# Attention block of a graph network: VectorE masks three in four tiles of the second pass, ScalarE copies values and the turned mask out of PSUM

## The diff under test

`VECTOR_MASKED` goes from four to six of every eight tiles of the second pass, so that TensorE adds the mask only for the last tile of every four. The copies of the value projection (64 of 128x512) and of the turned mask (32 of 128x1024 in 16 bits) out of PSUM go from VectorE to ScalarE; ScalarE takes the value copy ahead of the second pass's exponential of its slot, and the turned mask behind it, in the slot of the turn. The sums of exponentials lose their second buffer, and the logarithm is written to `c_all`, which gives the semaphore waits `ln_done` and `c_lo_done` in ScalarE's stream. The three bias columns and the constant -0.5 share one tensor, the variance is updated in place, and the 16-bit identity is read as every second 16-bit word of the 32-bit one.

```diff
--- before.py
+++ after.py
@@ -32,7 +32,7 @@
 LN_EPS = 1e-5
 STACK = 96
 P_RING = 8
-VECTOR_MASKED = (1, 3, 5, 7)
+VECTOR_MASKED = (0, 1, 2, 4, 5, 6)
 
 
 TILES = ([("o", t) for t in range(4)]
@@ -91,20 +91,17 @@
         part_hi = sb("part_hi", [P, 2, S], F32R)
         part_lo = sb("part_lo", [P, 2, S], F32R)
         y_tile = sb("y_tile", [P, 2, D], F32)
-        bq_col = sb("bq_col", [P, NT], F32)
-        bk_col = sb("bk_col", [P, NT], F32)
-        bv_col = sb("bv_col", [P, NT], F32)
+        cols = sb("cols", [P, 3 * NT + 1], F32)
+        bq_col, bk_col, bv_col = (cols[:, NT * i:NT * i + NT] for i in range(3))
+        minus_half = cols[:, 3 * NT:3 * NT + 1]
         bo_row = sb("bo_row", [P, D], F32)
         ident = sb("ident", [P, P], F32)
-        ident_b = sb("ident_b", [P, P], BF16)
-        minus_half = sb("minus_half", [P, 1], F32)
+        ident_b = ident[:].bitcast(BF16).rearrange("p (q two) -> p q two", two=2)[:, :, 1]
         stats = sb("stats", [P, 6], F32)
         mean_var = sb("mean_var", [P, 2, 2], F32)
-        var_eps = sb("var_eps", [P, 2, 1], F32)
         rstd = sb("rstd", [P, 2, 1], F32)
         neg_max = sb("neg_max", [P, 2, 16], F32)
-        exp_sum = sb("exp_sum", [P, 2, 16], F32)
-        ln_sum = sb("ln_sum", [P, 16], F32)
+        exp_sum = sb("exp_sum", [P, 16], F32)
         c_all = sb("c_all", [P, 16], F32)
         c_parts = sb("c_parts", [P, 2, 16], F32R)
         c_rows = sb("c_rows", [32, P], F32R)
@@ -257,9 +254,9 @@
             load_weight("q", Wq)
             load_weight("k", Wk)
             with nc.allow_non_contiguous_dma(reason="three bias vectors, once"):
-                sp.dma_start(bq_col[:], bq.rearrange("(t p) -> p t", p=P)).then_inc(small_in, 16)
-                sp.dma_start(bk_col[:], bk.rearrange("(t p) -> p t", p=P)).then_inc(small_in, 16)
-                sp.dma_start(bv_col[:], bv.rearrange("(t p) -> p t", p=P)).then_inc(small_in, 16)
+                sp.dma_start(bq_col, bq.rearrange("(t p) -> p t", p=P)).then_inc(small_in, 16)
+                sp.dma_start(bk_col, bk.rearrange("(t p) -> p t", p=P)).then_inc(small_in, 16)
+                sp.dma_start(bv_col, bv.rearrange("(t p) -> p t", p=P)).then_inc(small_in, 16)
             sp.dma_start(bo_row[:], bo.rearrange("(a d) -> a d", a=1).to_broadcast([P, D])).then_inc(small_in, 16)
             blocks(step, first=0)
             for s in y_out:
@@ -268,21 +265,19 @@
         @block.gpsimd
         def _(pool):
             nc.gpsimd.memset(ident[:], 0.0).then_inc(ident_done, 1)
-            nc.gpsimd.memset(minus_half[:], -0.5).then_inc(ident_done, 1)
+            nc.gpsimd.memset(minus_half, -0.5).then_inc(ident_done, 1)
             pool.wait_ge(ident_done, 2)
             nc.gpsimd.affine_select(out=ident[:], in_=ident[:], compare_op=ALU.not_equal, fill=1.0, base=0,
                                     pattern=[[-1, P]], channel_multiplier=1).then_inc(ident_done, 1)
-            pool.wait_ge(ident_done, 3)
-            nc.gpsimd.tensor_copy(ident_b[:], ident[:]).then_inc(ident_done, 1)
 
             def form_rstd(b, t):
 
                 if have(b):
                     pool.wait_ge(aggr_done, due(4 * b + t + 1))
-                    nc.gpsimd.tensor_scalar(var_eps[:, t % 2, :], mean_var[:, t % 2, 1:2], LN_EPS, None, ALU.add
+                    nc.gpsimd.tensor_scalar(mean_var[:, t % 2, 1:2], mean_var[:, t % 2, 1:2], LN_EPS, None, ALU.add
                                             ).then_inc(var_done, 1)
                     pool.wait_ge(var_done, due(4 * b + t + 1))
-                    nc.gpsimd.tensor_tensor(rstd[:, t % 2, :], var_eps[:, t % 2, :], minus_half[:], ALU.pow
+                    nc.gpsimd.tensor_tensor(rstd[:, t % 2, :], mean_var[:, t % 2, 1:2], minus_half, ALU.pow
                                             ).then_inc(rstd_done, 1)
 
             def add_bo(b, t):
@@ -345,14 +340,16 @@
                         g, qt, j = n // 16, n % 16 // 4, n % 4
                         col = 4 * j + qt
                         act.wait_ge(masked_max, due(64 * b + n + 1))
+                        if n % 16 == 0:
+                            act.wait_ge(ln_done, due(4 * b + g))
                         item = bank1(("s", (u - 1) % SLOTS))
                         nc.scalar.activation(item, item, ACT.Exp, scale=-1.0,
                                              bias=neg_max[:, g % 2, col:col + 1],
-                                             accum_out=exp_sum[:, g % 2, col:col + 1]).then_inc(exp1_done, 1)
+                                             accum_out=exp_sum[:, col:col + 1]).then_inc(exp1_done, 1)
                         if n % 16 == 15:
                             act.wait_ge(exp1_done, due(64 * b + n + 1))
-                            act.wait_ge(c_sum_done, due(4 * b + g))
-                            nc.scalar.activation(ln_sum[:], exp_sum[:, g % 2, :], ACT.Ln).then_inc(ln_done, 1)
+                            act.wait_ge(c_lo_done, due(4 * b + g))
+                            nc.scalar.activation(c_all[:], exp_sum[:], ACT.Ln).then_inc(ln_done, 1)
                     if u in O_HI_AT and have(k - 1):
                         g = O_HI_AT[u]
                         act.wait_ge(pv_done, due(16 * (k - 1) + 4 * g + 4))
@@ -369,6 +366,10 @@
                             wait_stack_loaded(*((b, i - 2) if i >= 2 else (b - 1, i + 6)))
                             bias = (bq_col if kind == "q" else bk_col)[:, n:n + 1]
                             nc.scalar.activation(part_hi[:, i % 2, :], psP[:, T % 2, :], ACT.Identity, bias=bias).then_inc(qk_hi_done, 1)
+                        elif kind == "v" and have(b):
+                            act.wait_ge(qkv_done, due(12 * b + QKV_TILES.index((kind, n)) + 1))
+                            act.wait_ge(pv_done, due(16 * (b - 1)))
+                            nc.scalar.activation(v_sb[:, parity, n, :], psP[:, T % 2, :], ACT.Identity).then_inc(v_done, 1)
                     b, n = pass2(k, u)
                     if have(b):
 
@@ -388,6 +389,13 @@
                                 act.wait_ge(qkv_done, due(12 * k))
                             nc.scalar.activation(hT_hi[:, :, P * n:P * n + P], bank1((kind, n, rel)).rearrange("p (t q) -> p t q", q=P),
                                                  ACT.Relu).then_inc(h_hi_done, 1)
+                        if kind == "m" and have(k):
+                            act.wait_ge(m_turned, due(2 * k + n + 1))
+                            act.wait_ge(scores2, due(64 * (k - 1) + 48 + 8 * n + 8))
+
+                            act.wait_ge(probs_masked, due(MASKED_ALL * (k - 1) + masked_before(48 + 8 * n + 8)))
+                            nc.scalar.activation(bias_k[:, 2 * n:2 * n + 2, :], bank1((kind, n, rel)).bitcast(BF16).rearrange("p (t q) -> p t q", q=S),
+                                                 ACT.Identity).then_inc(m_done, 1)
 
             blocks(step)
 
@@ -428,7 +436,7 @@
             def form_c(b, g):
 
                 dve.wait_ge(ln_done, due(4 * b + g + 1))
-                nc.vector.tensor_tensor(c_all[:], neg_max[:, g % 2, :], ln_sum[:], ALU.subtract).then_inc(c_sum_done, 1)
+                nc.vector.tensor_tensor(c_all[:], neg_max[:, g % 2, :], c_all[:], ALU.subtract).then_inc(c_sum_done, 1)
                 dve.wait_ge(c_sum_done, due(4 * b + g + 1))
                 dve.wait_ge(c_turned, due(4 * b + g))
                 nc.vector.tensor_scalar(c_parts[:, 0, :], c_all[:], 1.0 / SCALE, None, ALU.mult).then_inc(c_hi_done, 1)
@@ -448,14 +456,7 @@
                         out=hT_lo[:, :, P * n:P * n + P], in0=bank1((kind, n, rel)).rearrange("p (t q) -> p t q", q=P), scalar=0.0,
                         in1=hT_hi[:, :, P * n:P * n + P].bitcast(F32), op0=ALU.max, op1=ALU.subtract
                     ).then_inc(h_lo_done, 1)
-                elif kind == "m":
-                    dve.wait_ge(m_turned, due(2 * b + n + 1))
-                    dve.wait_ge(scores2, due(64 * (b - 1) + 48 + 8 * n + 8))
-
-                    dve.wait_ge(probs_masked, due(MASKED_ALL * (b - 1) + masked_before(48 + 8 * n + 8)))
-                    nc.vector.tensor_copy(bias_k[:, 2 * n:2 * n + 2, :], bank1((kind, n, rel)).bitcast(BF16).rearrange("p (t q) -> p t q", q=S)
-                                          ).then_inc(m_done, 1)
-                else:
+                elif kind == "c":
                     dve.wait_ge(c_turned, due(4 * b + n + 1))
                     dve.wait_ge(c_in, due(32 * (4 * b + n)))
                     nc.vector.tensor_copy(c_rows[:], bank1((kind, n, rel))[0:32, 0:P]).then_inc(c_rows_done, 1)
@@ -518,11 +519,7 @@
                             dve.wait_ge(y_plus_bo, due(4 * b + n + 1))
                             nc.vector.tensor_tensor(y_tile[:, n % 2, :], psP[:, T % 2, :], y_tile[:, n % 2, :], ALU.add
                                                     ).then_inc(y_done, 1)
-                        elif have(b) and kind == "v":
```

(9 more changed lines are left out.)

## The program it belongs to

```python
# x (16, 512, 512) f32; adj (16, 512, 512) int32, 0 or 1, ones on the diagonal; 16 heads of 32
h = jnp.maximum(_layernorm(x), 0.0)
q, k, v = heads(h @ Wq + bq), heads(h @ Wk + bk), heads(h @ Wv + bv)
scores = jnp.einsum('bhqd,bhkd->bhqk', q, k) / sqrt(32)
scores = jnp.where(adj[:, None] == 0, -jnp.inf, scores)
attn = jax.nn.softmax(scores, axis=-1)
o = jnp.einsum('bhqk,bhkd->bhqd', attn, v)          # back to (16, 512, 512)
out = x + (o @ Wo + bo)
```

## Baseline

| | before |
|---|---|
| time, median of 3 runs | 1763.75 us (1763.15 to 1766.16) |
| the profiled execution | time 1761.98 us, span 1760.2 us, mean granted TensorE clock 0.996 |
| TensorE (PE) busy | 1695.4 us, 96% |
| VectorE (DVE) busy | 1445.1 us, 82% |
| ScalarE (ACT) busy | 1445.0 us, 82% |
| GpSimd (POOL) busy | 139.8 us, 8% |

### One profiled run, no edit

The page is one execution under the profiler, slowest core; times in us unless marked ns, Lnnn a source line. Parts: engine busy times, 40 slices in busy tenths (PEclk is TensorE's granted clock), DMA queues, the critical chain, the costliest instruction groups (busy, mean ns, idle before and its releaser), DMA issues.

```text
span 1760.2 us, 27571 instructions
## 1 busy us (share of the span) xinstructions
PE 1695.4 (96%) x8129; PEld 1038.8 (59%) x8256; DVE 1445.1 (82%) x3493; ACT 1445.0 (82%) x3397; POOL 139.8 (8%) x200
## 2 busy tenths in 40 slices
PE   3989999999999999999999999999999999999997
PEld 2646666666666666666665666666566566666643
DVE  5778888888888888888888888888888888888783
ACT  2688888888888888888888888888888888888883
POOL 1000000001000001000001010010100001010010
PEclk9999999999999999999999999999999999999999
DMA  5434333333433344333333433334343333433311
GB/s 164 115 88 108 99 103 84 112 90 107 110 92 108 86 118 106 97 105 95 105 89 108 115 93 107 87 107 104 102 103 92 105 89 109 112 88 100 84 59 37
DMA packets 118677, 175.18 MB, mean 100 GB/s; under 512 B 32384, under 2 KB 34432, under 8 KB 118528
## 3 DMA queue, kind: packets, MB, share of 16 engines
q1 hardware_dynamic: 114432, 172.35, 36.1%
q10 hardware_dynamic: 4096, 1.06, 0.3%
HBM read 54.79 MB, written 16.78 MB: 41 GB/s over the span
## 4 chain that ended last, share of the span: by engine, by line
PE 89%; DVE 5%; ACT 3%; issue 1%; DMA 1%; SPq 0%; POOL 0%; POOLq 0%; DVEq 0%; ACTq 0%
PE ps L666 16%; PE psP L590 14%; PE psO L697 14%; PE psP L592 13%; PE psP L591 13%; PE ps L677 12%; PE ps L680 5%; PE ps L638 2%; DVE ps L488 2%; ACT ps L349 1%; PE ps L644 1%; DVE x_tile L416 1%; DVE probs L495 1%; DVE oT_lo L508 1%; ACT probs L379 1%
## 5 line engine op out<-in xcount | busy, mean ns | idle before, releaser
L488 DVE CUSTOM_DVE_ANT_0 ps<-ps,bias_q 128x512 f32<-128x512 f32 x1024 | 710.7, 695 | 237.3 <-PE ps L666 223.4
L349 ACT ACTIVATE ps<-ps,neg_max 128x512 f32<-128x512 f32 x1024 | 680.9, 665 | 76.8 <-DVE neg_max L488 43.7
L379 ACT ACTIVATE probs<-ps 128x512 f32<-128x512 f32 x1024 | 613.2, 599 | 123.9 <-PE ps L677 100.3
L666 PE MATMUL ps<-k_stack,q_stack 96*128 96x512 f32 x1024 | 447.7, 437 | 12.6 <-ACT ps L349 9.4
L677 PE MATMUL ps<-q_stack,k_stack 98*128 98x512 f32 x1024 | 408.6, 400 | 4.0 <-ACT probs L379 3.3
L495 DVE SCALAR_TENSOR_TENSOR probs<-bias_k,probs 128x512 f32<-128x512 bf16 x512 | 365.4, 714 | 13.1 <-ACT probs L379 13.1
L666 PEld LDWEIGHTS ps<-k_stack,q_stack 96*128 96x128 f32 x1024 | 192.4, 188 | 257.8 <-ACT ps L349 108.6
L697 PE MATMUL psO<-probs,v_sb 128*32 128x512 f32 x2048 | 273.2, 605 | 2.7 <-DVE probs L495 1.5
L677 PEld LDWEIGHTS ps<-q_stack,k_stack 98*128 98x128 f32 x1024 | 194.8, 190 | 43.0 <-ACT probs L379 14.7
L349 ACT ACTIVATION_READ_ACCUMULATOR ps<-ps,neg_max 128x1 f32 x1024 | 208.5, 204 | 0.0
L680 PE MATMUL ps<-bias_k,ident_b 128*128 128x512 bf16 x385 | 150.7, 391 | 0.0
(11 more groups left out here) (63 smaller groups left out, 1985.8 us busy)
## 6 DMA issues: line engine op xcount, KB each, us to landing
q_stack<-part_hi SPq DMA_DIRECT2D x512, 64.0 KB, 2.0
k_stack<-part_hi SPq DMA_DIRECT2D x512, 64.0 KB, 2.0
x_tile<-in_x_dram SPq DMA_DIRECT2D x64, 256.0 KB, 2.9
adj_tile<-in_adj_dram SPq DMA_DIRECT2D x64, 256.0 KB, 3.0
q_stack<-part_lo SPq DMA_DIRECT2D x256, 64.0 KB, 2.0
k_stack<-part_lo SPq DMA_DIRECT2D x256, 64.0 KB, 2.0
y_tile<-in_x_dram SPq DMA_DIRECT2D x64, 256.0 KB, 2.8
out_dram<-y_tile SPq DMA_DIRECT2D x64, 256.0 KB, 2.3
```

The costliest lines, as they stand in the source:

```text
L349: nc.scalar.activation(item, item, ACT.Exp, scale=-1.0, bias=neg_max[:, g % 2, col:col + 1], accum_out=exp_sum[:, g % 2, col:col + 1]).the ...
L379: nc.scalar.activation(probs[:, n % P_RING, :], ps2[:, n % 2, :], ACT.Exp, scale=SCALE).then_inc(exp2_done, 1)
L488: nc.vector.tensor_tensor_reduce(bank1(("s", u)), bank1(("s", u)), bias_q[:, qt, :], -SCALE, 3.0e38, ALU.add, ALU.min, neg_max[:, g % 2, c ...
L666: nc.tensor.matmul(bank1(("s", u)), q_stack[0:STACK, g, j, P * qt:P * qt + P], k_stack[0:STACK, g, j, :], start=True, stop=True).then_inc( ...
```

## Timing with the edit

New time over old: 0.9838, so faster.

The changed kernel takes 1738.38 us (median of four runs, 1734.83 to 1741.3) against 1764.95 us for the kernel before in the same measurement: a ratio of 0.9838, 95% interval 0.9823 to 0.9853. That is 26.6 us less, against 46 us forecast. The profiled execution took 1734.83 us, with a span of 1733.0 us.

A forecast was written before the change was run, and what follows sets the result against it. TensorE, busy 96% of the span, was taken to bound the kernel. From 1763.75 us, less 59 us for dropped mask products, plus 13 us of new waits, came 1718 us, with a range of 1704 to 1742 us.

The forecast's parts named there:

- The copies: 64 value copies and 32 turned masks, about 58 us, go from VectorE to ScalarE; no gain in the sum.
- new waits: TensorE waiting for late VectorE masks, 0.3 to 1.5 us a block, near 13 us in all.
- the products and their price: TensorE drops 256 of 512 mask products at about 0.23 us each, 59 us, or 3.7 us a block.
- waiting on the turned mask: ScalarE waits in its own stream for TensorE's turn of the mask, twice a block, and has room for it.
- The averages: In a 107 us block, VectorE has 96 us of work and ScalarE 95 us, against TensorE's 103 us; both fit.
- the stretches with the layer norm: VectorE, already busy 6.4 to 6.5 of 6.69 us, reaches some 7.0 us with added masks, against TensorE's 6.45.
- three score banks: Together with the ring of eight probability tiles, they take up part of VectorE's lag in the layer norm stretches.
- The fear: In layer norm stretches, one or two more masks give VectorE some 7.0 us of work against TensorE's 6.45.

## Looking back

### Why the prediction was right, and which term was mis-sized

**What sets the outcome.** The kernel got 26.6 us faster (1764.95 to 1738.38 us) because TensorE, which is busy nearly all the time, makes 256 mask products fewer. With nothing but the choice of masked tiles changed in the kernel before, it took 1734.5 us; with everything else of the change but that choice, 1768.8 us. The forecast of 1718 us, with a range of 1704 to 1742 us, took 59 us for these products less 13 us of new waits; the result lies near the upper end of the range. The prediction had the products and their price right: 0.23 us a product, by the distance between the starts of matmuls and not by the 0.39 us of their own rows. In the traces the stretch from a second-pass product to the second projection product behind it is 0.70 us with the mask product and 0.47 us without.

**The copies.** The prediction gave them no gain of their own and used them only to unload VectorE. That served no purpose: with the copies left on VectorE, it was busy 1136 us of 1200 us instead of 1100 us, and the kernel was as fast. Moving them, with the merged tensors, cost 0.05 to 0.27% when made alone. ScalarE had room for waiting on the turned mask, as predicted: with GpSimd's addition shortened in both kernels, the two slots in which TensorE turns the mask (53 and 61) were within 0.01 us of their due length, which is that of the kernel before with 0.23 us taken off or added for a mask product.

**The averages.** VectorE's 96 us and ScalarE's 95 us a block, against 103 us of TensorE, were about right, though they were taken from a window of 107 us where a block of the kernel before takes 105.4 us: over 1200 us in the steady part VectorE was busy 92% of the time and ScalarE 89%, which is 95 and 91 us of a 103.2 us block. An engine at 92%, or even 95%, did not set the pace.

**The step that failed: the new waits, put at 13 us.** Of the 59 us taken off TensorE, 32 us were lost again. The prediction expected the loss in the stretches with the layer norm, because VectorE's instructions add up to more there than TensorE's. Three of the late slots (12, 50 and 53 of the 64 in a block) do lie in or near such stretches, but the runs show two other causes.

1. *GpSimd holds VectorE up.* GpSimd adds the output bias to each tile of the output, 64 times, for 1.3 us. VectorE's masks, its small sums of 16 columns and the layer norm's normalisations, all with their tensors in SBUF, end late where they start beside it. In the kernel before 26 of VectorE's instructions were longer than the others of their kind, by 23 us in all, 17 of them masks; in the changed kernel, with half as many masks again, it was 54, by 36 us, 36 of them masks, and every one lay beside such an addition. The test is to cut the addition to one column: the kernel before goes to 1754.9 us and the changed one to 1711.8 us. The addition thus cost 10 us before and 27 us after, and the change alone is worth 43 us without it instead of 27 us. Those 16 us, good to about 3 us by the intervals of the runs, are the largest part of the missing 32 us. The additions may cost more because they stretched more instructions (36 us instead of 23 us) or because VectorE had less room to make it up; no run separates the two. The end of the run is in them: a stretch of 16 tiles in the last pass that took 21.6 us before and 25.7 us after, with TensorE's granted clock down at 0.81 on average, took 20.7 us in both kernels at full clock with the short addition. Giving TensorE more products in that stretch left it at 25.3 us.

2. *A wait that was already there.* The first output projection of a block (slot 0) waits for oT_lo, the low part of the attention output, from VectorE. TensorE waited for it 0.15 us even in the kernel before, where slot 0 took 1.55 us and slot 4, with the same products, 1.40 us. The mask product just ahead of the projection was dropped, 0.23 us, and bought nothing, as the wait grew by as much; and a mask now stands ahead of oT_lo on VectorE, so that the wait grew by another 0.39 us. That is 0.62 us in each block, or 10 us of the run (16 x 0.62), and it is there with the short addition too. When that mask was moved to another tile, and the mask product stayed dropped, slot 0 took 1.55 us instead of 1.93 us, exactly what it took before.

The remaining 6 us (32 - 16 - 10) are no better known than the 16 us. With the short addition in both kernels, they lie for the most part in the first and the last block, the rest in slots that are late by under 0.1 us; they were not separated.

**The stretches with the layer norm** cost the changed kernel nothing by themselves: with the short addition, no slot but slot 0 was over 0.1 us longer than due. That three score banks let the engines run a slot or two apart, so that the sum of an engine's work over 6.7 us says little, is the likely reason; it was not tested. The fear was not empty either: with VectorE's masks on other tiles, TensorE was late by 0.57 us a block in three slots (7 to 9) with a normalisation, where VectorE had no gap and no addition ran beside it.

**Where the masks stand** matters beyond slot 0, and not as simply as one might expect. With as many tiles masked by VectorE but the third of every four left to TensorE instead of the fourth, the kernel took 1745.2 us, 7 us more than the change: it won 0.9 us a block in two slots and lost more in others, 0.65 us of it where the layer norm's normalisation was held up beside GpSimd's addition and took 1.0 us longer in nine blocks.

### What to carry to other kernels

Taking work from the engine that is busy all the time pays by the distance between its instructions, except at places where it was already waiting for another engine: there work taken away buys nothing (slot 0, 0.23 us dropped), and work added costs nothing (slot 11, 1.60 us with and without a mask product). Look for such places first in the timeline. Before giving an engine more work, look at its longest instructions, not only at the mean: one that is sometimes twice as long as its kind is being held up by something, and more instructions of that kind will be held up more often. Here as much time hung on 64 additions of 1.3 us, of an engine that was 8% busy, as the whole change brought: 27 us.

### What the runs showed of the hardware

GpSimd and VectorE got in each other's way. GpSimd's 128x512 addition, 1.3 us alone, stretched masks of 0.69 us to as much as 1.78 us and 16-column sums of 0.17 us to 1.12 and 1.25 us; where VectorE's instruction had started first, the addition itself grew to as much as 1.83 us. VectorE's instructions with an operand in PSUM kept their length beside it, among them 67 score tiles' maxima in the changed kernel at 0.70 us or less; so did its statistics of the layer norm, which read one tensor from SBUF (8 of them beside an addition in the run with the masks on other tiles, each 0.67 us). The Trainium skill says this in "SBUF — State Buffer", section "SBUF: two separate sides": the two engines share a port pair under an exclusive lock, taken for a whole instruction, by a GpSimd instruction or by one of VectorE with two SBUF inputs or in a two-port mode, and the loser "fully blocks". By that rule the masks and the small sums, with two SBUF inputs each, are the ones to be held; the traces agree, with 36 masks and 11 small sums held and not one of the PSUM readers. Seven of the layer norm's normalisations, with one tensor input, were held as well; by which part of the rule, no run here shows.

TensorE's granted clock was at its lower level, 1.2 GHz, for 13.6 us in all between 1664 and 1691 us of the changed kernel; in the 4.8 us before it first fell TensorE was busy 3.37 us. With GpSimd's addition shortened the clock was 1.00 in the 16 tiles that had run at 0.81.

ScalarE took 1.02 us for the 128x1024 16-bit copy out of PSUM that VectorE did in 0.68 us, but 0.60 us for the 128x512 32-bit one against 0.69 us: which engine is the better one for a copy depends on its shape.
